# Column halves for the experts' input weights, and a new order of splits in a four-layer mixture-of-experts kernel

## The diff under test

The halves of an input matrix were its first and last 128 rows, all 1,024 columns each; they become all 256 rows of its first and last 512 columns. `quarter(q)` walks them in that order. `hidden` waits for each half where it begins to use it, and `output` does so for the halves of the output weights. In layers 0 and 2 VectorE splits the tokens of s+2 before it takes the last quarter of the activations, and both engines come to the output weights last in a quarter, one quarter later than before. In layer 3 the token split comes between the gating and the low part of the last quarter, and ScalarE's last `high_gated` comes behind `high_x`. In all three layers VectorE splits the input weights ahead of the low parts of the activations.

```diff
@@ -1228,13 +1228,17 @@
             def quarters2(next_is_half):
                 if not lead:
                     return (0, 1, 2, 3), (), (), ()
-                return ((0, 1), (2, 3), (), ()) if next_is_half else ((0,), (1,), (2,), (3,))
+                return ((0, 1), (2, 3), (), ()) if next_is_half else ((), (0,), (1,), (2, 3))
 
             def x_after(next_is_half):
                 return 1 if next_is_half else 3
 
             def quarters(next_is_half):
                 return ((0, 1), (2, 3), (), ()) if next_is_half else ((0,), (1,), (2, 3), ())
+
+            def quarter(q):
+                at = q % 2 * F + q // 2 * (F // 2)
+                return slice(at, at + F // 2)
 
             turned_banks = (1, 3) if swiglu else (2, 3)
             half = [(NT + 1 - u) // 2 for u in range(2)]
@@ -1288,8 +1292,9 @@
                     for m in range(n_in):
 
                         sp.wait_ge(*s_split[m](none_if_first(2 * s.t - 1 + h)))
-                        sp.dma_start(raw[m][:, h * F:(h + 1) * F],
-                                     w_ins[m][bass.ds(e, 1), h * P:(h + 1) * P, :].rearrange("a p f -> p (a f)"))\
+                        sp.dma_start(raw[m].rearrange("p (c f) -> p c f", c=DC)[:, :, h * (F // 2):(h + 1) * (F // 2)],
+                                     w_ins[m][bass.ds(e, 1), :, h * (F // 2):(h + 1) * (F // 2)]
+                                     .rearrange("a (c p) f -> p (a c) f", p=P))\
                             .then_inc(s_raw[m][h].sem, 16)
 
                 def load_out(s, e, h):
@@ -1407,12 +1412,12 @@
                         t_eng.wait_ge(*(s_act, s_gated)[m](s.events + p - 1))
 
                 def hidden(s):
-                    for m in range(n_in):
-                        t_eng.wait_ge(*s_split[m](2 * s.t + 2))
                     t_eng.wait_ge(*s_xsplit(s.t + 1))
                     x_now = [x_cols(s, z) for z in range(2)]
                     for p in range(s.n):
                         for m in range(n_in):
+                            if p % (s.n // 2) == 0:
+                                t_eng.wait_ge(*s_split[m](2 * s.t + 1 + p // (s.n // 2)))
                             o = bank(p if n_in == 1 else 2 * m + p % 2)
                             hidden_bank_free(s, m, p)
                             if s.half:
@@ -1442,7 +1447,6 @@
                         ins.then_inc(s_turned.sem, 1)
 
                 def output(s):
-                    t_eng.wait_ge(*s_split2(2 * s.t + 2))
                     t_eng.wait_ge(*s_y[s.u](s.it))
                     left = [h_half(s.u, z) if s.half else h_part[s.u][z] for z in range(2)]
                     per_event = FC // s.n
@@ -1451,6 +1455,8 @@
                         for f in range(FC):
                             if n == 0 and f % per_event == 0:
                                 t_eng.wait_ge(*s_hsplit(s.events + f // per_event + 1))
+                            if n == 0 and f % (FC // 2) == 0:
+                                t_eng.wait_ge(*s_split2(2 * s.t + 1 + f // (FC // 2)))
                             ins = product(o, ([z[:, f, n * P:(n + 1) * P] for z in left],
                                               [out_parts[s.u * lead][z][:, f, :] for z in range(2)]),
                                           f == 0, f == FC - 1)
@@ -1489,8 +1495,8 @@
                     if q == 0:
                         if not s.first(2):
                             a.wait_ge(*s_hps(s.at(-1).events))
-                    a.copy(in_parts[m][s.u][0].rearrange("p c f -> p (c f)")[:, q * 512:(q + 1) * 512],
-                           raw[m][:, q * 512:(q + 1) * 512]).then_inc(s_hi[m].sem, 1)
+                    a.copy(in_parts[m][s.u][0].rearrange("p c f -> p (c f)")[:, quarter(q)], raw[m][:, quarter(q)])\
+                        .then_inc(s_hi[m].sem, 1)
 
                 def high2(s, q):
                     if q % 2 == 0:
@@ -1551,8 +1557,6 @@
                             high_gated(s, q - 2)
                         if not s.half and q >= 1:
                             high_gated(s, q - 1)
-                        if not s.half and q == FPAIRS - 1:
-                            high_gated(s, q)
                     elif not s.half:
                         a.wait_ge(*s_hps(s.events + q + 1))
                         if not s.first() or q >= 2:
@@ -1582,13 +1586,15 @@
                     if k == 1:
                         for p in range(FPAIRS):
                             activate(Step(0, 0), p)
+                        if swiglu:
+                            high_gated(Step(0, 0), FPAIRS - 1)
                     high_x(Step(0, k))
 
                 def step(s):
                     for q in range(4):
-                        for q2 in quarters2(s.at(1).half)[q]:
-                            if s.at(lead).exists():
-                                high2(s.at(lead), q2)
+                        if not lead:
+                            for q2 in quarters2(s.at(1).half)[q]:
+                                high2(s, q2)
                         if s.at(1).exists():
                             activate(s.at(1), q)
                         for q1 in quarters(s.at(1).half)[q]:
@@ -1599,6 +1605,11 @@
                             evict(s.at(-1))
                         if q == x_after(s.at(1).half) and s.at(2).exists():
                             high_x(s.at(2))
+                        if swiglu and q == FPAIRS - 1 and s.at(1).exists() and not s.at(1).half:
+                            high_gated(s.at(1), q)
+                        if lead and s.at(1).exists():
+                            for q2 in quarters2(s.at(1).half)[q]:
+                                high2(s.at(1), q2)
 
                 steps(a, step)
                 evict(Step(0, NT - 1))
@@ -1606,9 +1617,8 @@
             def vector(v):
                 def low(m, s, q):
                     v.wait_ge(*s_hi[m](4 * s.t + q + 1))
-                    part = slice(q * 512, (q + 1) * 512)
-                    hi, lo = (z.rearrange("p c f -> p (c f)")[:, part] for z in in_parts[m][s.u])
-                    ins = v.tensor_tensor(lo, raw[m][:, part], hi.bitcast(FP32), ALU.subtract)
+                    hi, lo = (z.rearrange("p c f -> p (c f)")[:, quarter(q)] for z in in_parts[m][s.u])
+                    ins = v.tensor_tensor(lo, raw[m][:, quarter(q)], hi.bitcast(FP32), ALU.subtract)
                     if q % 2 == 1:
                         ins.then_inc(s_split[m].sem, 1)
 
@@ -1695,21 +1705,26 @@
                         if not lead:
                             for q2 in quarters2(s.at(1).half)[q]:
                                 low2(s, q2)
+                        x_now = q == 3 and not s.at(1).half and s.at(2).exists()
+                        if x_now and not swiglu:
+                            low_x(s.at(2))
                         if s.at(1).exists():
                             first_part(s.at(1), q)
-                        if lead and s.at(1).exists():
-                            for q2 in quarters2(s.at(1).half)[q]:
-                                low2(s.at(1), q2)
-                        if s.at(1).exists():
-                            second_part(s.at(1), q)
+                        if x_now and swiglu:
+                            low_x(s.at(2))
                         for q1 in quarters(s.at(1).half)[q]:
                             if s.at(2).exists():
                                 for m in range(n_in):
                                     low(m, s.at(2), q1)
+                        if s.at(1).exists():
+                            second_part(s.at(1), q)
                         if q == 0 and not s.first():
                             evict_with_bias(s.at(-1))
-                        if q == x_after(s.at(1).half) and s.at(2).exists():
+                        if q == 1 and s.at(1).half and s.at(2).exists():
                             low_x(s.at(2))
+                        if lead and s.at(1).exists():
+                            for q2 in quarters2(s.at(1).half)[q]:
+                                low2(s.at(1), q2)
                     if searching(s):
                         cap_search["raise_limits"](v, ch, s.t - 2)
                     if L == 3 and s.now and s.k == NT - 1:
```

## What the kernel has to compute

```python
# layer 0: D = 256, F = 1024, E = 8, TOP_K = 2
h = gelu(einsum('bnd,edf->benf', x, w1))
expert_out = einsum('benf,efd->bend', h, w2)
output = einsum('bne,bend->bnd', comb, expert_out)
# layer 2: relu(x @ W1 + b1) @ W2 + b2
# layer 3: (silu(x @ gate_w) * (x @ up_w)) @ down_w
```

## The kernel as it stood

| | before |
|---|---|
| median of 3 runs | 2060.03 us (2051.13 to 2064.55) |
| profiled execution | 2059.23 us |
| its span | 2057.5 us |
| PE busy | 1603.7 us (78%) |
| DVE busy | 1444.0 us (70%) |
| ACT busy | 878.0 us (43%) |
| chain that ended last | PE 52%, DVE 22%, issue 13%, POOL 5%, DMA 4%, ACT 3% |
| mean granted TensorE clock | 0.867 |

### Its profile

How to read it: one execution, slowest core, us unless ns; L and a number is a source line. 1 busy time by engine, 2 the same in 40 slices (tenths; PEclk the granted TensorE clock), 3 DMA queues, 4 the chain that set the end, 5 groups by cost and what they waited for, 6 DMA issues and landing times.

```text
span 2057.5 us, 33125 instructions
## 1 busy us (share of the span) xinstructions
PE 1603.7 (78%) x10588; PEld 1486.5 (72%) x10588; DVE 1444.0 (70%) x2914; ACT 878.0 (43%) x1701; POOL 505.0 (25%) x596
## 2 busy tenths in 40 slices
PE   3886399998488788885764988984797289999993
PEld 3776398988477777774564988884687189999993
DVE  4875777775787466666347777775875669898985
ACT  2441356664234222222213666651342157666761
POOL 2431134443142100000001333332432113323221
PEclk9996699999699689997756999997898589999997
DMA  2001376764300200000014766653001247666654
GB/s 72 1 0 42 121 232 206 236 207 140 101 0 1 77 21 0 0 0 0 1 41 144 228 213 206 210 186 106 11 0 42 97 167 242 212 222 211 249 193 141
DMA packets 152994, 235.66 MB, mean 115 GB/s; under 512 B 18280, under 2 KB 120828, under 8 KB 152892
## 3 DMA queue, kind: packets, MB, share of 16 engines
q1 hardware_dynamic: 141660, 203.74, 30.3%
q0 software_dynamic: 11232, 30.69, 4.5%
HBM read 210.66 MB, written 23.72 MB: 114 GB/s over the span
## 4 chain that ended last, share of the span: by engine, by line
PE 52%; DVE 22%; issue 13%; POOL 5%; DMA 4%; ACT 3%; SPq 1%; DVEq 0%; POOLq 0%; ACTq 0%
PE psum L1382 10%; PE psum L1384 10%; PE psum L1383 10%; PE psum L1822 3%; PE psum L1823 3%; PE psum L1824 3%; PE psum L901 3%; DVE w_parts L1611 3%; POOL probs L486 3%; DVE h_parts L1643 2%; DVE x L1750 2%; PE psum L562 2%; PE psum L2032 1%; DMA arena<-xn_scratch,ids_now 1%; PE psum L913 1%
## 5 line engine op out<-in xcount | busy, mean ns | idle before, releaser
L1382 PE MATMUL psum<-xT_parts,w_parts 128*128 128x256 f32 x1024 | 310.1, 303 | 70.7 <-DVE xT_parts L1625 50.7
L1383 PE MATMUL psum<-xT_parts,w_parts 128*128 128x256 f32 x1024 | 305.5, 298 | 0.0
L1384 PE MATMUL psum<-xT_parts,w_parts 128*128 128x256 f32 x1024 | 304.9, 298 | 0.0
L1382 PE MATMUL psum<-w_parts,h_parts 128*128 128x256 f32 x936 | 272.5, 291 | 3.3 <-DVE w_parts L1619 3.3
L1382 PEld LDWEIGHTS psum<-xT_parts,w_parts 128*128 128x128 f32 x1024 | 213.5, 209 | 77.2 <-issue 67.3
L1384 PE MATMUL psum<-w_parts,h_parts 128*128 128x256 f32 x936 | 265.3, 283 | 0.0
L1383 PE MATMUL psum<-w_parts,h_parts 128*128 128x256 f32 x936 | 265.2, 283 | 0.0
L1611 DVE TENSOR_TENSOR w_parts<-arena,w_parts 128x512 fp32r<-128x512 f32 x368 | 236.5, 683 | 32.8 <-ACT w_parts L1492 32.7
L1492 ACT CAST w_parts<-arena 128x512 fp32r<-128x512 f32 x368 | 210.4, 625 | 111.0 <-DMA arena<-in_L_ffn_gate_w 38.1
L1503 ACT CAST w_parts<-arena 128x512 fp32r<-128x512 f32 x276 | 163.0, 625 | 148.1 <-PE psum L1384 124.6
L1383 PEld LDWEIGHTS psum<-xT_parts,w_parts 128*128 128x128 f32 x1024 | 213.9, 209 | 0.0
(11 more groups left out here) (343 smaller groups left out, 3552.3 us busy)
## 6 DMA issues: line engine op xcount, KB each, us to landing
arena<-in_L_ffn_w SPq DMA_DIRECT2D x92, 512.0 KB, 4.9
arena<-in_L_ffn_W SPq DMA_DIRECT2D x92, 512.0 KB, 5.3
arena<-in_L_ffn_gate_w SPq DMA_DIRECT2D x46, 512.0 KB, 5.8
arena<-in_L_ffn_up_w SPq DMA_DIRECT2D x46, 512.0 KB, 5.3
arena<-in_L_ffn_down_w SPq DMA_DIRECT2D x46, 512.0 KB, 6.1
y_back<-ys_scratch SPq DMA_DIRECT2D x48, 256.0 KB, 3.7
xn_scratch<-arena SPq DMA_DIRECT2D x3, 2048.0 KB, 7.5
arena<-in_L_ffn_b SPq DMA_DIRECT2D x23, 128.0 KB, 4.3
```

Of the source, the lines that this page charges most:

```text
L1382: t_eng.matmul(o, ah, bh, start=first, stop=False)
L1383: t_eng.matmul(o, ah, bl, start=False, stop=False)
L1384: return t_eng.matmul(o, al, bh, start=False, stop=last)
```

## On the chip

The kernel needs nearly the same time, 0.35% more.

The changed kernel took 2070.0 us (median of 20 runs, 2063.33 to 2080.48) against 2064.7 us before (20 runs): a ratio of 1.0035, 95% interval 1.0018 to 1.0051. It is slower by a third of a per cent, and that small sum hides two large terms.

| | layer 0 | layer 2 | layer 3 | profiled span |
|---|---|---|---|---|
| before | 269.2 us | 289.1 us | 385.5 us | 2057.5 us |
| after | 278.8 us | 303.4 us | 372.0 us | 2067.9 us |

A forecast was written before the change was run, and what follows sets the result against it. It took TensorE to be nearly full in the expert steps, waiting mainly for VectorE's split of the tokens' low part. From 2060 us, 38 us gained and about 10 us given back made 2032 us, range 2008 to 2062.

The forecast's parts named there:

- 38 us back: Expert steps: splitting tokens about 2.4 us earlier recovers three quarters of TensorE's 50.7 us idle ahead of first hidden matmuls.
- 10 us given back: Output weights split last free buffers later, holding input loads: 7 more waits of about 1.4 us, about 10 us lost.
- The sentence on the other side: Strongest opposing case: each of 48 full steps waits 1.8 us for late loads, 86 us, giving about 2108 us.
- waits for halves of the weights bring little: Waiting for halves of the weights removes little, as no row shows TensorE held long by input weights; no size given.
- the bytes are the same: The change moves the same bytes as before; no time was added or taken off for this.

## Afterwards

### Why the prediction was wrong

It said 2032 us, range 2008 to 2062, faster. Measured were 2070.0 us, slower by 0.35%, which the prediction had as an outcome within 1% with a chance of 0.28. Its account was: 38 us back because VectorE splits the tokens earlier, 10 us given back because weight loads start later.

- **The step that failed is the size of the term on the other side**, "7 such waits more of about 1.4 us in one layer's length, about 10 us given back". It measured 49 to 61 us: the changed kernel took 2070.0 us, 2021.2 with the output weights' splits back in their old order, and 2008.9 with the splits left last and the queue's input loads put first. The mechanism had been named, but it was priced by the one wait for loads that the old trace showed, ScalarE's 7 waits for output weights in layer 2. The load that the new order delays is another one, that of the input weights, for which the old trace had hardly a wait after the first load. A load with slack, one that lands some time before it is wanted, shows no wait; its price lies in the slack that the change uses up (how long that slack was, no row shows). ScalarE's waits for input loads went from 3 to 27 in layer 0 and from 3 to 35 in layer 2.
- **This is the main cause of the measured outcome.** SyncE's queue issues an output load ahead of the input load of the same half, and waits for the output buffer first. As the output weights are now split last, the input load stands behind that wait and lands after ScalarE and VectorE want it: 24 waits of 1.8 us on average in 240 us of layer 0, where there had been none. With the queue's order alone turned round, input loads first, and every other part of the change kept, these waits were gone and the kernel took 2008.9 us against 2062.2 before (ratio 0.9734, interval 0.9687 to 0.9782).
- **The gain came out at the size that was forecast, in part by luck.** The 38 us rested on TensorE's wait for the tokens' low part, 50.7 us of idle time, and on a token split that comes about 2.4 us sooner, nearly the whole of a wait. With the output weights' splits in their old order and the rest of the change kept, the kernel took 2021.2 us, and 2056.8 with the tokens late again in layers 0 and 2: 35.6 us for the early tokens. But in the profiles of these two kernels TensorE's waits for the token split in these layers fell only from 52.4 to 29.1 us, by less than half. The two layers became 44.6 us shorter in these profiles: 28.5 us less idle time, and 16.1 us less busy time for the same matmuls, at a granted clock of 0.98 and 0.96 against 0.96 and 0.91 with the tokens late. The prediction had no term for the clock; whether the shorter waits raised it was not tried apart.
- **The sentence on the other side had the right mechanism.** It had each of 48 full steps wait 1.8 us, 86 us. Layer 3 splits its output weights first in a step, which the change leaves so, and did not lose; without its 16 full steps the sum is 32 x 1.8 = 58 us. That this stands near the 49 to 61 measured is partly luck: the 1.8 us were the longest wait for another load, and a wait of ScalarE is not yet one of TensorE.
- **That waits for halves of the weights bring little was right.** With row halves back, for the loads, the splits and the waits, the kernel took 2070.1 us, as with column halves. That the bytes are the same and cost the same was right too: more and shorter pieces made no difference in time.

Taken one after the other the terms are: early tokens -36 us, what remains of the change -6 (with tokens late and output splits in the old order the ratio to the kernel before is 0.9972, interval 0.9946 to 0.9998), late input loads +49, together +7 us, as 0.35% of 2065 us is. Each term is the step from one kernel to the next, so that they must add up about so; the sum is no further test, and in another order the terms could differ. What gave layer 3 its share is open: in the profile before, its steps from the first to the last output matmul took 349.1 us, and in every later one 339 to 342, with row or column halves and with the input splits in either place. TensorE's waits for the tokens there fell from 11.3 to between 6.6 and 7.7 us. Its own token split and ScalarE's reordered high part were not tried apart.

### What to carry to other kernels

When a change moves the work that frees a buffer, follow the queue that waits for that buffer: an in-order queue holds every later load behind it, also the ones whose buffers are free. List for each queue its waits in the order of issue beside the order in which the engines now release them; here issuing the input loads first was worth 61 us (2070.0 to 2008.9). And price such a delay by the slack of the load that is held, not by the waits that the old trace happens to show. When a gain is made of waits that go, look at the granted clock as well: here 16.1 of 44.6 us were matmuls that took less time, not waits.

### What the runs showed of the hardware

Input loads of half as long rows raised the DMA packets from 152,994 to 176,547 and cost no time that shows: 2070.0 us with them and 2070.1 with row halves in the same order, with the hardware queue's packets at 30.2% and 29.7% of the engines' span. Landings were longer in places. In layer 2 the median of all weight loads was 6.6 us with column halves after the change, 5.3 when the order of issue alone was changed, and 5.2 when the rows alone were, so either one brings it back; why the two together lengthen it, no run shows. In layer 3 the second input matrix landed in 6.1 us (median) in each of the five kernels with column halves, and in 5.3 and 5.2 in the two with row halves; the first one's median moved between 3.6 and 6.2 us without such an order.
